# Moving the projection of v behind the output projections in a pipelined windowed-attention kernel

**Profiler page.** How to read it: one execution, slowest core, us unless ns; L and a number is a source line. 1 busy time by engine, 2 the same in 40 slices (tenths; PEclk the granted TensorE clock), 3 DMA queues, 4 the chain that set the end, 5 groups by cost and what they waited for, 6 DMA issues and landing times.

```text
span 327.1 us, 9556 instructions
## 1 busy us (share of the span) xinstructions
PE 269.9 (83%) x3809; PEld 183.3 (56%) x3809; DVE 272.3 (83%) x500; ACT 238.3 (73%) x476; POOL 188.4 (58%) x158
## 2 busy tenths in 40 slices
PE   6936966798979987998789897998799797879874
PEld 2313545674666556664666566655666366666642
DVE  5699598996989699896989698969987679799775
ACT  4622673999497968898697949796788829775942
POOL 8700856558353796369835895379636955436110
PEclk9965697999999999999999999999999989999999
DMA  4796237613662077404861367306740526100203
GB/s 140 170 133 98 73 48 172 66 42 47 124 91 69 21 92 141 138 2 55 181 113 45 45 119 130 98 12 76 160 83 2 58 42 97 68 2 2 98 35 128
DMA packets 148422, 27.12 MB, mean 83 GB/s; under 512 B 135441, under 2 KB 139669, under 8 KB 148377
## 3 DMA queue, kind: packets, MB, share of 16 engines
q1 hardware_dynamic: 147512, 25.98, 41.5%
q10 hardware_dynamic: 864, 0.53, 0.8%
HBM read 13.91 MB, written 4.19 MB: 55 GB/s over the span
## 4 chain that ended last, share of the span: by engine, by line
PE 39%; DVE 26%; ACT 22%; issue 12%; POOL 1%; ACTq 0%; DVEq 0%; POOLq 0%
PE ps_m L1203 7%; PE ps_o L1184 7%; DVE v_diag L839 6%; ACT att L669 5%; PE ps_s L1141 4%; PE ps_m L1216 4%; DVE v_parts L828 3%; ACT xn L548 3%; PE ps_m L1104 3%; PE ps_t L1166 3%; ACT probs L643 2%; ACT ps_s L649 2%; PE ps_m L1112 2%; PE ps_m L1121 2%; PE ps_s L1151 2%
## 5 line engine op out<-in xcount | busy, mean ns | idle before, releaser
L498 POOL TENSOR_TENSOR probs<-probs,inv_sum 128x1024 f32<-128x1024 f32 x32 | 61.2, 1913 | 60.4 <-DVE inv_sum L856 60.4
L1184 PEld LDWEIGHTS ps_o<-pt,v_diag 128*128 128x128 f16 x1488 | 49.9, 99 | 51.2 <-issue 30.8
L1184 PE MATMUL ps_o<-pt,v_diag 128*128 128x64 f16 x1488 | 54.4, 194 | 24.5 <-DVE pt L860 16.4
L643 ACT ACTIVATE probs<-ps_s 128x512 f32<-128x512 f32 x64 | 38.3, 598 | 49.8 <-PE ps_s L1151 49.4
L839 DVE TENSOR_SCALAR v_diag<-v_parts,batch_of_row 128x2048 f16<-128x2048 f16 x64 | 58.7, 958 | 15.7 <-PE ps_o L1184 15.6
L1141 PE MATMUL ps_s<-k_diag,q_diag 128*128 128x64 f16 x1536 | 58.7, 197 | 2.4 <-DMA q_diag<-q_parts 2.4
L1141 PEld LDWEIGHTS ps_s<-k_diag,q_diag 128*128 128x128 f16 x1536 | 56.8, 101 | 5.1 <-issue 4.3
L845 DVE TENSOR_REDUCE row_max<-ps_s 128x16 bf16<-128x512 f32 x64 | 43.3, 677 | 9.7 <-PE ps_s L1141 9.6
L669 ACT ACTIVATE att<-ps_o 32x256 f32<-32x256 f32 x124 | 46.0, 371 | 2.9 <-PE ps_o L1184 1.8
L492 POOL TENSOR_TENSOR half_sum<-probs 128x512 f32<-128x512 f32 x32 | 42.0, 1312 | 10.1 <-ACT probs L643 10.1
L860 DVE TENSOR_TENSOR pt<-ps_t,pt 128x512 f16<-128x512 f32 x62 | 40.2, 649 | 0.2 <-ACT pt L658 0.2
(11 more groups left out here) (135 smaller groups left out, 428.4 us busy)
## 6 DMA issues: line engine op xcount, KB each, us to landing
x_sb<-in_x SPq DMA_DIRECT2D x8, 512.0 KB, 4.1
c_sb<-in_ctx SPq DMA_DIRECT2D x8, 512.0 KB, 3.9
q_diag<-q_parts SPq DMA_DIRECT2D x128, 32.0 KB, 2.5
xr_sb<-in_x SPq DMA_DIRECT2D x8, 512.0 KB, 3.9
k_diag<-k_parts SPq DMA_DIRECT2D x28, 128.0 KB, 2.4
result<-x SPq DMA_DIRECT2D x14, 256.0 KB, 2.6
x<-in_L_ffn_qweight SPq DMA_DIRECT2D x4, 256.0 KB, 4.5
k_diag<-k_parts ACTq DMA_DIRECT2D x4, 128.0 KB, 4.9
```

What stands on the lines that cost most here:

```text
L498: pool.tensor_tensor(src, src, inv_sum[:, o % 2, :].unsqueeze(2).broadcast_to([P, CELLS, KB]), ALU.mult).then_inc(normed, 1)
L643: act.activation(bank_of_probs(k), ps_s[k % S_BANKS][:, :], ACT.Exp, scale=float(HD) ** -0.5).then_inc(exped, 1)
L1184: last = pe.matmul(value_banks(at, q // 2)[:, q % 2, cell:cell + 64], v_diag[:, vp, 4 * q + j, half * HH:(half + 1) * HH, :, :] .rearrange ...
```

**Old kernel.**

- time, median of 3 (lowest to highest): 328.02 us (327.09 to 328.35)
- profiled execution: its time, its span: 328.88 us, 327.1 us
- PE busy, share of the span: 269.9 us, 83%
- DVE busy: 272.3 us, 83%
- ACT busy: 238.3 us, 73%
- POOL busy: 188.4 us, 58%
- chain that ended last, by engine: PE 39%, DVE 26%, ACT 22%, issue 12%, POOL 1%
- transfers: 27.12 MB, mean 83 GB/s

**Computes.**

```python
# layernorm over the 512 positions
x = x + xattn(layernorm(x), ctx)
x = x + ffn(layernorm(x))

def xattn(x, cond):
    q = Wq @ x + bq; k = Wk @ cond + bk; v = Wv @ cond + bv   # per batch, 64 x 512
    k, v = pad(k, left=8, right=7), pad(v, left=8, right=7)
    dots[t, w] = sum_d q[d, t] * k[d, t + w] * hd ** -0.5      # w = 0..15, per head
    attn = softmax(dots, over w)
    out[d, t] = sum_w attn[t, w] * v[d, t + w]
    return Wo @ out + bo

def ffn(x):                                                    # over the 512 positions
    return (x @ dequantise(qweight)).astype(float16) + bias
```

**Modification.** The v of the next step is projected at the end of slot 7 (half 0) and in the next slot 0 (half 1), when the output projections of slots 5 and 6 have been read out of the banks; before, it stood in slots 4 and 5, ahead of them. Its copies to SBUF, its remainders and its two turns follow in slots 0 to 2, and the `v_diag` operations are spread over slots 2 to 4. The output projection waits for q and k to be read out instead of for v. x2's second turn moves from slot 0 to slot 1, and the turns of x2 wait for v. ctx is loaded in slot 1 for the step ahead (before: slot 6, for two steps ahead), and the norm of x, with its root, is made earlier, at the end of slot 6.

```diff
--- before.py
+++ after.py
@@ -402,8 +402,8 @@
                         spread_k(sp, at.shift(1), s - 5)
                     if nxt and s == 5:
                         spread_q(at.shift(1), 0)
-                    if nxt and more and s == 6:
-                        load_c(at.shift(2))
+                    if done and nxt and s == 1:
+                        load_c(at.shift(1))
                     if cur and s == 7:
                         load_residual(at)
                     if nxt and s == 7:
@@ -502,7 +502,7 @@
                 for s in slots:
                     if cur and not done and s == 2:
                         root(at.shift(1), mean_var, x_var, rstd, shift, x_rstd)
-                    if cur and s == 6 and at.k + 2 < STEPS:
+                    if cur and s == (4 if done else 6) and at.k + 2 < STEPS:
                         root(at.shift(2), mean_var, x_var, rstd, shift, x_rstd)
                     for st, o in lagged_octet(s, SUM_LAG, cur, done, at):
                         half_sums(st, o)
@@ -687,19 +687,18 @@
 
             def step(at, done2, done, cur, nxt, slots=range(SLOTS)):
                 for s in slots:
-                    if done2 and s == 1:
-                        main_of_x2t(at.shift(-2), 0)
-                        main_of_x2t(at.shift(-2), 1)
+                    if done and s == 0:
+                        v_half_out(at, 0)
+                    if done2 and s in (1, 2):
+                        main_of_x2t(at.shift(-2), s - 1)
                     if done2 and s in (2, 3):
                         ffn_out(at.shift(-2), s - 2)
-                    if nxt and s == (0 if done else 2):
+                    if nxt and not done and s == 2:
                         norm_x(at.shift(1))
-                    if nxt and s in (3, 4):
-                        q_taken_out(at.shift(1), s - 3)
+                    if nxt and s == 4:
+                        q_taken_out(at.shift(1), 1)
                     if nxt and s in (4, 5):
                         k_taken_out(at.shift(1), s - 4)
-                    if nxt and s in (5, 6):
-                        v_half_out(at.shift(1), s - 5)
                     if cur:
                         exp_bank(at, s)
                     for st, o in lagged_octet(s, TAKE_LAG, cur, done, at):
@@ -708,6 +707,12 @@
                         main_of_probs(st, q)
                     if cur:
                         window_bank(at, s)
+                    if done and s == 0:
+                        v_half_out(at, 1)
+                    if nxt and s == 2:
+                        q_taken_out(at.shift(1), 0)
+                    if cur and s == (6 if done else 7) and at.k + 2 < STEPS:
+                        norm_x(at.shift(2))
                     if done and s == 7:
                         norm_x1(at.shift(-1), 0)
                         norm_x1(at.shift(-1), 1)
@@ -928,28 +933,27 @@
                         maxima(at, s)
                     if cur and not done and s in (0, 1, 4):
                         dequantise((1, 2, None, None, 3)[s])
-                    if done2 and s == 1:
-                        rest_of_x2t(at.shift(-2), 0)
-                        rest_of_x2t(at.shift(-2), 1)
                     if cur and not done and s == 1:
                         moments_x(at.shift(1))
                     if cur and s == (3 if done else 5) and at.k + 2 < STEPS:
                         moments_x(at.shift(2))
+                    if done and s == 0:
+                        v_diagonals(at.shift(-1), 1, range(2, NB))
+                    if done and s in (0, 1):
+                        rest_of_v(at, s)
+                    if done and s == 1:
+                        turn_v(at, 0)
+                    if done2 and s in (1, 2):
+                        rest_of_x2t(at.shift(-2), s - 1)
+                    if done and s == 2:
+                        turn_v(at, 1)
+                    if cur and s in (2, 3, 4):
+                        v_diagonals(at, 0, (range(0, 1), range(1, 2), range(2, NB))[s - 2])
                     if cur and s == 5:
                         v_diagonals(at, 1, range(0, 2))
-                    if nxt and s in (5, 6):
-                        rest_of_v(at.shift(1), s - 5)
-                    if done and s == 0:
-                        v_diagonals(at.shift(-1), 1, range(2, NB))
-                    if done and s == 1:
-                        turn_v(at, 1)
-                    if cur and s in (2, 4):
-                        v_diagonals(at, 0, range(s - 2, s))
                     if done and s in (6, 7):
                         residual(at.shift(-1), s - 6)
                         moments_x1(at.shift(-1), s - 6)
-                    if nxt and s == 7:
-                        turn_v(at.shift(1), 0)
                     for st, o in lagged_octet(s, SUM_LAG, cur, done, at):
                         invert(st, o)
                     for st, q in lagged(s, REST_LAG, cur, done, at):
@@ -1113,7 +1117,9 @@
 
             def project_v(at, half):
 
-                if at.k > 0:
+                if at.k > 1:
+                    pe.wait_ge(x1_ready, at.shift(-2).after(2, half))
+                elif at.k > 0:
                     pe.wait_ge(k_out if half else q_out, at.after(2, 1))
                 else:
                     pe.wait_ge(k_rest if half else q_rest, 1)
@@ -1194,7 +1200,7 @@
                 if is_last(at):
                     pe.wait_ge(p_rest, at.after(8, 6 + pr))
                 elif nxt:
-                    pe.wait_ge(v_rest, at.shift(2).after(2, pr))
+                    pe.wait_ge(k_out if pr else q_out, at.shift(2).after(2, 1))
                 else:
                     pe.wait_ge(ff_out, at.shift(-1).after(2, pr))
                 some = slice(quads[0], quads[-1] + 1)
@@ -1206,6 +1212,8 @@
 
             def turn_x2(at, pr):
                 pe.wait_ge(x2_ready, at.after(2, pr))
+                if at.k + 2 < STEPS:
+                    pe.wait_ge(v_rest, at.shift(2).after(2, pr))
                 for c in range(KC):
                     last = pe.transpose(out_bank(at, pr)[:, c * P:(c + 1) * P], x2_of(at, pr)[:, c * P:(c + 1) * P], ident[:, :])
                 last.then_inc(ft_done, 1)
@@ -1229,21 +1237,24 @@
                         turn_probs(st, q)
                     if cur and s < SLOTS - 1:
                         scores(at, s + 1)
-                    if done2 and s == 0:
-                        turn_x2(at.shift(-2), 0)
-                        turn_x2(at.shift(-2), 1)
+                    if done and s == 0:
+                        project_v(at, 1)
+                    if done2 and s in (0, 1):
+                        turn_x2(at.shift(-2), s)
                     if nxt and s == SLOTS - 1:
                         scores(at.shift(1), 0)
-                    if done2 and s in (1, 2):
-                        feed_forward(at.shift(-2), s - 1)
+                    if done2 and s == 1:
+                        feed_forward(at.shift(-2), 0)
                     if nxt and s in (2, 3):
                         project_q(at.shift(1), s - 2)
+                    if done2 and s == 2:
+                        feed_forward(at.shift(-2), 1)
                     if nxt and s in (3, 4):
                         project_k(at.shift(1), s - 3)
-                    if nxt and s in (4, 5):
-                        project_v(at.shift(1), s - 4)
                     if done and s in (5, 6):
                         project_out(at.shift(-1), s - 5, nxt)
+                    if nxt and s == 7:
+                        project_v(at.shift(1), 0)
 
             def ending(last, prev):
                 values(prev, 7)
```

**Outcome.** New time over old: 1.0094, so slower.

The changed kernel takes 330.84 us (median of 7, 328.98 to 332.68) against 328.02 us: ratio 1.0094, 95% interval 1.0066 to 1.0122. It is slower by 2.8 us where a gain of 7.8 was forecast. All times in this document are of the kernels' fast state, except three of the four executions, and with them the trace, of the run that moves k's second read-out.

A forecast was written before the change was run, and what follows sets the result against it. The prediction took slot-by-slot hand-over between engines, none of them full, to set the step. Removing 2.9 us and adding 1.7 nets 1.2 per step; about 6.5 steps give 7.8, from 328.0 to 320.2 us, range 314 to 329.

The forecast's parts named there:

- The term taken off slot 5: Slot 5: the output projection's 0.93 us wait for v's remainder goes, and half of v on PE, about 1.0.
- the count of the steps: Whole run: about 6.5 steps feel the net gain of 1.2 us per step, 7.8 us in all.
- The removed part: Slots 4 and 5: the wait for v's remainder and both halves of v leave, together 2.9 us per step.
- Slot 4's term: Slot 4: the other half of v leaves PE, another 1.0 us per step.
- slot 7's: Slot 7: one half of v lands where PE stands 1.80 us before the next `values`, so it costs nothing.
- The added part: Slots 0 to 2: v's other half costs perhaps 0.5 us, DVE's added work 1.2; 1.7 per step.
- The named danger: Late ctx load plus DVE's heavier slots 0 to 2 give back 3.5 us a step: about 332 us, slower 0.14.

**Why the prediction was wrong.**

The prediction summed 2.9 us removed and 1.7 added per step, 1.2 gained, times about 6.5 steps: 7.8 us. The kernel lost 2.8 us. Two steps of that sum failed. The term taken off slot 5, 1.9 us, gave 0.3, and a middle step gained 0.1 us instead of 1.2. And the count of the steps took step 1 for a middle one; step 1 turned next to nothing into a loss.

**The main cause of the loss is step 1, which the sum didn't contain.** "About 6.5 steps feel it" took every step for a middle step. Before the change, v of step 1 was projected in step 0, which has room, and step 1 was a short step of 30.91 us, without a feed-forward. After the change the work on v stands in step 1's own slots 0 to 2: step 1 takes 34.57, and step 0 gets back only 1.12. With v of step 1 alone put back in step 0, the kernel took 327.22 us, ratio 0.9986 to the kernel before (0.9959 to 1.0013) instead of 1.0094; steps 0 and 1 together fell by 3.4 us, and steps 2 to 5 stayed as they were. The wait is in the trace. Timelines of ScalarE, VectorE and PE at the start of step 1 in the changed kernel:

```profile
...
59.72 1.51 ACT L548 ACTIVATE xn<-x_sb,shift,rstd 128x512 f32<-128x512 f32 x2
61.13 0.82 ACT L635 ACTIVATE v_pairs<-ps_m,biases 128x512 f16<-128x512 f32 x1
...
```

```profile
61.99 0.79 DVE L823 SCALAR_TENSOR_TENSOR v_pairs<-ps_m,biases,v_pairs 128x512 f16<-128x512 f32 x1 [2.14 <-ACT v_pairs L635]
...
63.64 0.63 DVE L865 TENSOR_TENSOR pt<-ps_t,pt 128x512 f16<-128x512 f32 x1
...
```

```profile
...
64.33 0.87 PE L1190 MATMUL ps_o<-pt,v_diag 128*128 128x64 f16 x24 [2.28 <-DVE pt L865]
...
```

v's read-out (the copy out of PSUM) stands behind the norm of x on ScalarE; DVE, in order, waits 2.14 for it with the probabilities' remainder queued behind; PE waits 2.28 for that remainder. With v put back the wait at this place was 0.38. Step 7 also takes longer in the trace (2.43 us more), but v's leaving shortens step 6 by about as much: with v of step 7 put back as well, step 7 fell by 2.10 us, step 6 rose by 2.09, and the time was 327.84 us, no different within its interval.

**The removed part was too large: slot 5 gave 0.3, not 1.9.** The prediction took off a wait of 0.93 for v's remainder and a half of v on PE, 1.0. Both were covered: the output projection also needs ScalarE's take-out of the attention, its copy out of PSUM. ScalarE in the kernel before, the same slot:

```profile
...
186.01 1.52 ACT L669 ACTIVATE att<-ps_o 32x256 f32<-32x256 f32 x4
...
```

It ended at 187.53; the output projection started at 188.55. Only the last 1.0 us of this slot was v's at all, and the half of v ran while PE had to wait anyway. After the change PE reaches this slot sooner, but k's second read-out (two copies), which stands in front of the take-out, does not: it started 0.72 us before the slot's `scores` (151.29 against 152.01) instead of 2.14 (183.61 against 185.75). So the take-out came later against its slot, and PE waited 1.62. With these two copies moved behind the take-out, the stretch fell from 5.64 to 5.00. A wait put down to its last releaser hides those that end just before it.

**Slot 4's term and slot 7's were right or better.** The half of v out of slot 4 gave 1.22 for 1.0. In slot 7 the half of v was to cost nothing, and the stretch fell by 0.85: v's turn of 1.24 no longer stands there on DVE in front of the probabilities' remainder, and PE's wait of 1.80 for that remainder is gone. Nothing was priced for slot 6 to 7, and it took 0.59 more, 0.48 of it PE's wait for the spread of k.

**The added part was right in size and wrong in its meaning.** The prediction priced the other half and DVE's slots 0 to 2 at 1.7; slot 0 to 1 measured +1.60. The stretch is not one price among others, though: it is where the step's chains meet, and time freed elsewhere came back there as waits. With the spread of q issued ahead of k's, PE's wait of 0.48 for k went, and the four middle steps took 141.75 us instead of 141.68. With k's second copies moved behind the take-out, so that slot 5 shortened to 5.00, PE's wait for v's remainder in slot 0 rose from 0.35 to 2.35, and the kernel took 340.2 us or more. With v's first half read out earlier and two `v_diag` moved behind the probabilities in slot 0, the kernel took 342.86 us; of the 2.6 us that the stretches from slot 0 to 2 lost in a step, 1.2 went with a granted clock of 0.71 behind a wait of 2.39.

One part of why the middle steps gained nothing is DVE's own load: it is busy about 33.4 us of 35.4 in a middle step, where it had been busy 30.34 of 35.56. With 5.2 us of `v_diag` left out, the kernel took 327.64 us, 2.6 less, about half. The load is not the whole: with k's second copies moved, DVE was busy 9.1 us less in the traced execution, and even the fastest one took 9.4 us more than the changed kernel. How the rest divides between DVE's waits for ScalarE and those for GpSimd no run separates.

**VectorE's load rose by 2.9 us a step with no instruction added.** 2.2 of it is `v_diag`: eight operations took 7.42 us per step before and 9.61 after, and the new order puts more of them beside GpSimd's work. The Trainium skill, page "SBUF — State Buffer", section "Who interferes with whom", says that an operation such as `tensor_scalar` can, in a mode that uses two ports, hold a port pair that VectorE shares with GpSimd for its whole length; whichever engine comes second is blocked until then. The trace agrees in the lengths, though it doesn't show which engine blocked the other: 0.75 us for one with GpSimd idle, 1.77 each on average (3.54 for two) with GpSimd at work, and GpSimd's k remainder took 1.60 there instead of 1.16. With k's second copies moved, GpSimd was idle in the second half of the same two operations, and they took 2.33. No run took this overlap away alone, so how much of the time it costs stays open.

**The named danger was half right.** The prediction's way to the slower side, about 332 us, joined a late ctx load with DVE's heavier slots 0 to 2. No wait for ctx appears: k's projection waits 0.56 for k's read-out, not for the load. The feed-forward did wait for x2's remainder, 0.30. The measured 330.84 us lies near the named 332, but its main cause, step 1, was not in that way.

**What to carry to other kernels.**

Price a move in a pipelined kernel by the steps that exist: work that goes from step n to step n + 1 leaves step 0, where it was cheap, and enters step 1, which may be short because its own late work isn't there yet. Before a wait is taken off, look at the next thing that the same instruction needs and when that was ready; here it was ready 1.0 us before the start, and the forecast of 1.9 became 0.3. When an engine runs in order and is nearly full, put nothing that waits for another engine in front of what the main chain needs.

**What the runs showed of the hardware.**

Issuing is not free: eight issues for the spread of q (32 KB each) took 6.35 us of the issuing queue in the changed kernel, 0.8 each, and k's second spread stood behind them. One issue for the load of ctx (512 KB) took 0.47.

```profile
...
152.62 6.35 SPq L392 DMA_DIRECT2D q_diag<-q_parts  x8
159.07 1.27 SPq L310 DMA_DIRECT2D k_diag<-k_parts  x2
...
```

The same `v_diag` on VectorE took 0.75 us with GpSimd idle and 1.77 with GpSimd at work, and the trace shows the difference as busy time, not as a wait. Here the busy time of VectorE rose from 272.3 to 291.1 us with the same 500 instructions; such a rise is a reason to look for new meetings of the two engines.

A wait of PE could be followed by a lower granted clock, and then cost more than itself: behind a wait of 2.39 us the clock was 0.71 in the stretch that followed. It is not so each time: in step 6, a wait of 1.96 us was followed by 0.50 in the kernel before, and one of 1.95 us by 1.00 with v of step 7 put back.
